# Graph attention without an attention matrix: rows sorted by q, running sums, one gathered row per output

**Trace summary.** The page is one execution under the profiler, slowest core; times in us unless marked ns, Lnnn a source line. Parts: engine busy times, 40 slices in busy tenths (PEclk is TensorE's granted clock), DMA queues, the critical chain, the costliest instruction groups (busy, mean ns, idle before and its releaser), DMA issues.

```text
span 2084.6 us, 33464 instructions
## 1 busy us (share of the span) xinstructions
PE 2033.4 (98%) x12400; PEld 1302.1 (62%) x12400; DVE 1672.0 (80%) x2585; ACT 1225.6 (59%) x1437; POOL 84.9 (4%) x298
## 2 busy tenths in 40 slices
PE   3899999999999999999999999999999999999998
PEld 3754666655666656666656666556666556666553
DVE  6879888888788887888887878887878887888862
ACT  2456555665565665565665566665566665556642
POOL 1000000000000000000000000000000000000000
PEclk8999999999999999999999999999999999999999
DMA  4031223221223221222212222312232212222111
GB/s 162 21 112 41 102 92 111 101 89 62 101 91 111 101 75 67 107 94 110 102 61 80 93 108 101 111 45 97 91 111 101 108 44 101 91 111 101 71 42 71
DMA packets 61870, 186.94 MB, mean 90 GB/s; under 512 B 20113, under 2 KB 20113, under 8 KB 57745
## 3 DMA queue, kind: packets, MB, share of 16 engines
q1 hardware_dynamic: 59968, 186.02, 24.2%
q10 hardware_dynamic: 1872, 0.53, 0.2%
HBM read 119.02 MB, written 67.50 MB: 89 GB/s over the span
## 4 chain that ended last, share of the span: by engine, by line
PE 90%; DVE 6%; DMA 1%; ACT 1%; issue 1%; POOL 0%; ACTq 0%; DVEq 0%; POOLq 0%
PE psO L710 59%; PE psY L696 31%; DVE unused L550 2%; DVE att_f L570 1%; DVE att_sb L575 1%; DMA att_sb<-in_L_gnn_wk_dram 1%; DVE stats L450 1%; DMA rows<-ab_rows 0%; DVE y_sb L527 0%; PE psO L733 0%; DVE x_sb L590 0%; ACT rows L348 0%; DVE h_sb L472 0%; ACT rows L350 0%; DVE qmax L535 0%
## 5 line engine op out<-in xcount | busy, mean ns | idle before, releaser
L710 PE MATMUL psO<-att_sb,y_sb 128*128 128x512 f16 x6144 | 1333.8, 379 | 6.8 <-DVE x_sb L590 4.4
L710 PEld LDWEIGHTS psO<-att_sb,y_sb 128*128 128x128 f16 x6144 | 601.1, 98 | 727.6 <-DVE x_sb L590 6.4
L696 PE MATMUL psY<-w_sb,h_sb 128*128 128x257 f16 x5952 | 676.6, 276 | 4.9 <-DVE y_sb L527 4.7
L696 PEld LDWEIGHTS psY<-w_sb,h_sb 128*128 128x128 f16 x5952 | 670.7, 144 | 13.4 <-DVE y_sb L527 6.2
L550 DVE SCALAR_TENSOR_TENSOR unused<-rows,r_col 128x1024 bf16<-128x1024 f32 x256 | 313.6, 1281 | 53.1 <-ACT rows L350 53.1
L570 DVE SCALAR_TENSOR_TENSOR att_f<-rows,e_col,att_a 128x1024 f32<-128x1024 f32 x256 | 322.0, 1281 | 32.5 <-ACT att_a L361 32.2
L575 DVE TENSOR_TENSOR att_sb<-att_f,att_sb 128x1024 f16<-128x1024 f32 x256 | 311.2, 1225 | 21.6 <-ACT att_sb L366 21.6
L378 ACT ACTIVATE y_sb<-psY 128x514 f16<-128x514 f32 x256 | 153.4, 599 | 286.4 <-PE psY L696 286.1
L366 ACT ACTIVATE att_sb<-att_f 128x1024 f16<-128x1024 f32 x256 | 269.9, 1054 | 69.3 <-DVE att_f L570 59.8
L384 ACT ACTIVATE psO<-psO,bias,out_scale 128x512 f32<-128x512 f32 x256 | 186.1, 736 | 198.9 <-PE psO L710 198.9
L590 DVE TENSOR_TENSOR x_sb<-psO,x_sb 128x512 f32 (+1 forms) x256 | 170.3, 686 | 163.3 <-ACT psO L384 161.7
(11 more groups left out here) (54 smaller groups left out, 271.5 us busy)
## 6 DMA issues: line engine op xcount, KB each, us to landing
x_sb<-in_x_dram SPq DMA_DIRECT2D x128, 512.0 KB, 5.6
out_dram<-x_sb SPq DMA_DIRECT2D x128, 512.0 KB, 3.0
rows<-ab_rows SPq DMA_DIRECT2D x32, 1024.0 KB, 4.7
rows<-q_row SPq DMA_DIRECT2D x32, 512.0 KB, 3.4
att_sb<-in_adj_dram SPq DMA_DIRECT2D x4, 256.0 KB, 6.4
q_row<-qk_col SPq DMA_DIRECT2D x32, 4.0 KB, 1.4
ab_rows<-ab_col SPq DMA_DIRECT2D x32, 8.0 KB, 1.5
att_sb<-in_L_gnn_wq_dram ACTq DMA_DIRECT2D x1, 256.0 KB, 4.5
```

The source lines that it names most:

```text
L696: step = nc.tensor.matmul(psY[:, t % 2, j, 0:WB], h_of(b)[:, hp, c, t:N:NT], w_sb[:, wp, c, j * WB:(j + 1) * WB], start=(c == 0 and n == 0 ...
L710: step = nc.tensor.matmul(psO[:, g % OB, :], y_sb[:, par, yp, t, o * P:(o + 1) * P], att_sb[:, par, ap, t, half * MH:(half + 1) * MH], sta ...
```

**Old kernel.**

| | before |
|---|---|
| timed, median of three runs | 2085.74 us |
| span of the profiled execution | 2084.6 us |
| TensorE busy | 2033.4 us (98%) |
| VectorE busy | 1672.0 us (80%) |
| ScalarE busy | 1225.6 us (59%) |
| GpSimd busy | 84.9 us (4%) |
| DMA | 186.94 MB, mean 90 GB/s |
| chain that ended last | PE 90%, DVE 6% |

**Computes.**

```python
h = jnp.maximum(_layernorm(x, axis=-1), 0.0)              # x: 32 x 512 x 1024 fp32
q = jnp.einsum('c,bcn->bn', wq, h)
k = jnp.einsum('c,bcn->bn', wk, h)
scores = q[:, None, :] + k[:, :, None]
scores = jnp.where(scores > 0, scores, 0.01 * scores)     # leaky relu
att = jax.nn.softmax(scores, axis=-1)                     # 1024 x 1024 per batch
agg = jnp.einsum('bcn,bmn->bcm', h, att)
out = jnp.einsum('oc,bcm->bom', adj, agg) + bm[None, :, None]
return x + jax.nn.relu(out)
```

**Patch.** A score is q of a column plus k of a row, and the leaky relu has only two pieces. For an output row with k, the columns with q > -k take one exponential, and the rest the other, so two sums over the columns sorted by q, cut at one place, replace the row of attention weights. The new kernel does this per batch:

- y is kept in fp32 with q, k and two weights u1, u2 beside it (yst). VectorE counts for each column how many have larger q (its rank), and GpSimd scatters the rows of 2064 bytes to DRAM (ysort) by that rank, in eight indirect DMAs. ScalarE counts by Sign where each output row cuts the sorted order.
- The sorted rows come back, eight consecutive ones on each partition (tb, one buffer). TensorE forms, in fp32, each partition's starting sums with triangle matrices weighted by u1 and u2 (on GpSimd); VectorE runs the sums on along the eight rows in each of the two directions.
- The sums go to DRAM as a table of 1025 rows of 4128 bytes, and GpSimd gathers one row per output row, in eight indirect DMAs. ScalarE and VectorE combine its two halves, TensorE transposes them back in fp32, and bias, relu and x follow as before.

Period k works on batch k+1 (h and y), k (ranks and scatter), k-1 (sums and table) and k-2 (gather and output). The periods are a Python loop, all written out, where the kernel before had a hardware loop.

```diff
+            def load_sorted(b, i):
+                sp.wait_ge(s_scat, 128 * (b + 1))
+                if b >= 1:
+                    sp.wait_ge(s_tabw[i], 16 * b)
+                sp.dma_start(tb[:, 2 * i:2 * i + 2, RW:TW], rows_of(ysort, 0)[:, 2 * i:2 * i + 2, :])\
+                  .then_inc(s_rel[i // 2], 16)
...
+            def scatter(b, h):
...
+                for t in range(4 * h, 4 * h + 4):
+                    nc.gpsimd.indirect_dma_start(ysort, bass.IndirectOffsetOnAxis(ap=rank[:, t:t + 1], axis=0),
+                                                 yst[:, t, :], None).then_inc(s_scat, 16)
...
+            def weighted_triangles(b, h):
+                pool.wait_ge(s_rel[h], 32 * (b + 1))
...
+                    step = nc.gpsimd.tensor_tensor(lu[:, i, 4 * h:4 * h + 4, :], m, u, ALU.mult)
+                step.then_inc(s_lu, 1)
...
+            def gather(b, h):
+                if h == 0:
+                    for i in range(4):
+                        pool.wait_ge(s_tabw[i], 16 * (b + 1))
...
+                for t in range(4 * h, 4 * h + 4):
+                    nc.gpsimd.indirect_dma_start(gat[:, t, :], None, tab[b % 2],
+                                                 bass.IndirectOffsetOnAxis(ap=ri[:, b % 2, t:t + 1], axis=0))\
+                      .then_inc(s_gat[h], 16)
+
+            for k in PERIODS:
+                if is_batch(k):
+                    q_diagonals(k, 0)
+                if is_batch(k):
+                    q_diagonals(k, 1)
+                if is_batch(k - 1):
+                    weighted_triangles(k - 1, 0)
+                    weighted_triangles(k - 1, 1)
+                if is_batch(k - 2):
+                    gather(k - 2, 0)
+                    gather(k - 2, 1)
+                if is_batch(k + 1):
+                    inverse_root(k + 1)
+                if is_batch(k):
+                    scatter(k, 0)
+                    scatter(k, 1)
...
+            def sign(b, t):
...
+                nc.scalar.activation(junk_a[:, t % 2, :], qrow[:, :], ACT.Sign, bias=kcol[:, b % 2, t:t + 1],
+                                     scale=qk_scale[:, 0:1], accum_out=ssum[:, b % 2, t:t + 1]).then_inc(s_sgn, 1)
...
+            def rank_of(b, t):
...
+                nc.vector.scalar_tensor_tensor(junk_d[:, t % 2, :], qrow[:, :], yst[:, t, QC:QC + 1], tie[:, lo:lo + N],
+                                               ALU.subtract, ALU.is_gt, accum_out=rkf[:, t:t + 1]).then_inc(s_rk, 1)
...
+            def combined(b, t):
+                dve.wait_ge(s_tsc, b * NT + t + 1)
+                dve.wait_ge(s_a, 2 * b + t // 4 + 1)
+                nc.vector.scalar_tensor_tensor(gat[:, t, 1:O + 1], gat[:, t, 1:O + 1], aco[:, t:t + 1],
+                                               gat[:, t, RW + 1:RW + O + 1], ALU.mult, ALU.add).then_inc(s_comb, 1)
...
+            def sum_before(b, j):
...
+                    nc.vector.scalar_tensor_tensor(s1, ys, u1, tb[:, j - 1, 0:O + 1], ALU.mult, ALU.add)\
+                      .then_inc(s_ch, 1)
...
+            for k in PERIODS:
+                rb, hb, ob, cb = k, k + 1, k - 2, k - 1
...
+                if R:
...
+                    q_and_k(rb)
+                    for t in range(4):
+                        rank_of(rb, t)
+                if H:
                     for o in range(CT):
+                        h_lo(hb, o)
+                if CC:
+                    small_steps(cb)
+                if OO:
+                    denominators(ob, 0)
+                    for t in range(4):
+                        combined(ob, t)
+                if R:
+                    for t in range(4, NT):
+                        rank_of(rb, t)
+                if OO:
+                    denominators(ob, 1)
+                    for t in range(4, NT):
+                        combined(ob, t)
+                for i in range(NT):
+                    if CC:
+                        sums(cb, i)
+                    if OO:
+                        add(ob, i)
+                if is_batch(k + 2):
+                    layer_stats(k + 2)
...
+            def seeds(b):
...
+                for h in range(2):
+                    pe.wait_ge(s_lu, 2 * b + h + 1)
+                    for j in range(4 * h, 4 * h + 4):
+                        for i in range(2):
+                            step = nc.tensor.matmul(psC[:, i, :], lu[:, i, j, :], tb[:, j, RW + 1:RW + O + 1],
+                                                    start=(j == 0), stop=(j == NT - 1))
+                step.then_inc(s_C, 1)
```

More of the change, by code:

```diff
@@ L48, in preln_graph_attention_kernel @@
     CT, OT, NT = C // P, O // P, N // P
[L49 to L53, removed]
+    XS = 4
     WC = O + 2
     WB = WC // 2
+    GROUPS = 2 * OT
     EPS = 1e-5
     SLOPE = 0.01
-    ATT_SCALE = 2.0 ** 15
-    Z_CAP = 80.0
     MIN_SCALE = 2.0 ** -120
     EXPONENT_BITS = 0x7F800000
-    q_dram = nc.dram_tensor("q_row", [N], f32).ap()
-    ab_dram = nc.dram_tensor("ab_rows", [2, N], f32).ap()
+    Z_CAP = 40.0
+    RW = O + 4
+    QC, U2C, U1C = O + 1, O + 2, O + 3
+    TW = 2 * RW
+    TIE = -(2.0 ** -60)
+    ysort = nc.dram_tensor("ysort", [N, RW], f32).ap()
+    tab = [nc.dram_tensor(f"tab{i}", [N + 1, TW], f32).ap() for i in range(2)]
     ctx = ExitStack()
@@ L97, in preln_graph_attention_kernel @@
         rs3 = sb("rs3", [P, CT], f32)
[L98 to L104, removed]
+        kcol = sb("kcol", [P, 2, NT], f32)
+        qmax = sb("qmax", [P, 1], f32)
+        nb = sb("nb", [P, 2, 2], f32)
+        zcol = sb("zcol", [P, 2, NT], f32)
+        rcol = sb("rcol", [P, 4, NT], f32)
+        rkf = sb("rkf", [P, NT], f32)
+        rank = sb("rank", [P, NT], u32)
+        ssum = sb("ssum", [P, 2, NT], f32)
+        ri = sb("ri", [P, 2, NT], u32)
+        dcol = sb("dcol", [P, 2], f32)
+        nu2 = sb("nu2", [P, NT], f32)
+        d1 = sb("d1", [P, NT], f32)
         den = sb("den", [P, NT], f32)
-        rden = sb("rden", [P, NT], f32)
-        ab_col = sb("ab_col", [P, 2, NT], f32)
+        bco = sb("bco", [P, NT], f32)
+        aco = sb("aco", [P, NT], f32)
         bias = sb("bias", [P, OT], f32)
@@ L116, in preln_graph_attention_kernel @@
         at = 2 * OT * C + 2 * C
[L117 to L126, removed]
+        qk_w = prep[:, at:at + 2 * CT].rearrange("p (j c) -> p j c", j=2)
+        qk_ws = prep[:, at + 8:at + 8 + 2 * CT].rearrange("p (j c) -> p j c", j=2)
+        amax = prep[:, at + 16:at + 22]
+        amax_g = prep[:, at + 24:at + 30]
+        pow2 = prep[:, at + 32:at + 38]
+        inv2 = prep[:, at + 40:at + 46]
+        zero_row = prep[0:1, at + 48:at + 48 + RW]
         psY = ctx.enter_context(nc.psum_tensor("psY", [P, 2, 2, 512], f32))
-        psO = ctx.enter_context(nc.psum_tensor("psO", [P, OB, MH], f32))
-        x_loaded = [[sem(f"x_loaded{o}_{p}") for p in range(2)] for o in range(CT)]
+        psC = ctx.enter_context(nc.psum_tensor("psC", [P, 2, 512], f32))
+        psT = ctx.enter_context(nc.psum_tensor("psT", [P, 2, 512], f32))
+        x_loaded = [[sem(f"x_loaded{o}_{i}") for i in range(XS)] for o in range(CT)]
         x_stored = [sem(f"x_stored{o}") for o in range(OT)]
@@ L151, in preln_graph_attention_kernel @@
         s_ydone = sem("y_done")
[L152 to L170, removed]
+        s_ev = sem("y_row_ready")
+        s_qd = sem("q_diagonals_ready")
+        s_qb = sem("q_spread")
+        s_qrow = sem("q_row_ready")
+        s_kc = sem("k_column_ready")
+        s_qm = sem("qmax_ready")
+        s_nb = sem("minus_qmax_ready")
+        s_z = sem("z_ready")
+        s_r = sem("r_ready")
+        s_u = sem("weights_ready")
+        s_rk = sem("rank_counted")
+        s_rank = sem("rank_ready")
+        s_sgn = sem("signs_summed")
+        s_ri = sem("table_row_ready")
+        s_scat = sem("rows_sorted")
+        s_rel = [sem(f"sorted_loaded{h}") for h in range(2)]
+        s_lu = sem("weighted_triangles_ready")
+        s_D = sem("weight_seeds_done")
+        s_C = sem("seeds_done")
+        s_Dr = sem("weight_seeds_summed")
+        s_nu = sem("minus_u2_ready")
+        s_r0 = sem("row0_ready")
+        s_ch = sem("sum_row_ready")
+        s_tabw = [sem(f"table_written{i}") for i in range(4)]
+        s_row0 = sem("row0_written")
+        s_gat = [sem(f"gathered{h}") for h in range(2)]
+        s_dn = sem("den_step")
+        s_den = sem("b_ready")
+        s_a = sem("a_ready")
+        s_tsc = sem("second_scaled")
+        s_comb = sem("combined")
+        s_T = sem("transposed")
         s_relu = sem("relu_ready")
@@ L175, in preln_graph_attention_kernel, with is_batch, before_done, after_done @@
         block = ctx.enter_context(nc.Block())
[L177 to L218, removed]
+        def is_batch(b):
+            return 0 <= b < NB
+        PERIODS = range(-2, NB + 2)
+        def before_done(b, j):
+            return b * 2 * NT + max(1, 2 * j)
+        def after_done(b, j):
+            return b * 2 * NT + min(2 * j + 3, 2 * NT)
+        def rows_of(dram, first):
```

(178 more changed lines are left out.)

596 lines of the change are left out of this document (238 added, 358 removed).

**Forecast.** The prediction took a loop through the single table buffer to bound the kernel: 47 us, stretched by queueing to 54 us a period. 32 x 54 + 115 = 1843 us; it predicted 1840 us, range 1640 to 2090.

**After the run.** Change in run time: +30.6%.

The changed kernel takes 2724.82 us (median of four runs, 2723.5 to 2725.64), the kernel before 2085.8 us beside it: a ratio of 1.3062, 95% interval 1.3044 to 1.3081. It is 639 us slower.

A forecast was written before the change was run, and what follows sets the result against it.

The forecast's parts named there:

- The work of each engine: Busy time per batch in the new kernel: TensorE 45 us, VectorE 45, ScalarE some 37, DMA at least 46.
- no engine alone fills 65 us: Steady state: no single engine fills the old 65 us batch, so a loop should set the period.
- The feared cost of an indirect DMA: On GpSimd, unpriced by any row: over 2 us for each of 16 a batch would bring the period to 66 us.
- the loop that was to set the period: Last table write through sorted load, gathers, sums and adds, with a single table buffer: 47 us, stretched to 54 us.
- triangles: Weighted triangles in the loop, after the last sorted load: 3 us.
- gathers: Eight gathers behind the triangles on GpSimd: 4.2 MB, 11.5 us at full rate, 14 with landing.
- combination: Combination in the loop, after the gathers: 4 us.
- sums and adds: VectorE's sums and adds in the loop: 24 x 0.69 = 16.5 us.
- queueing: With DMA nearly full at the same time, queueing was expected to stretch the loop from 47 to 54 us.
- table write and sorted load: In the loop: last table write of 1 MB, 4.7 us, then last sorted load, about 4 us.
- The rival that was named for a slower kernel: Slow indirect DMAs on GpSimd delay sums and next sorted load: period 66 us, 2227 us; chance of slower 0.19.
- Filling and draining: Filling and draining the deeper pipeline, added once to the 32 periods: about 115 us.

The follow-up runs named there:

- the reordered kernel: Against the changed kernel, only order on ScalarE, VectorE and TensorE: ranks together, combination, sums and adds before y rows, h between, transposes back before y products; 2091.41 us.

**Why the prediction was wrong.**

The main cause of the slowdown is the order of the work in the engines' queues. It closes the four stages of a period into one ring, so that most of their work runs one after the other and not side by side: 83 us a period against 65.2 in the kernel before. With only the order changed on ScalarE, VectorE and TensorE, the same instructions and the same 543 MB took 2091.4 us instead of 2724.8 (the reordered kernel, below); the kernel before takes 2085.6 beside it.

Point by point, the forecast was 1840 us, in a range of 1640 to 2090.

- The work of each engine was sized well. TensorE was put at 45 us a batch, VectorE at 45, ScalarE at 37, DMA at 46 or more. A window of 82.5 us, just under a period of the changed kernel, shows 50.9, 46.2, 36.6 and 45.4 (a DMA share of 0.55). TensorE's excess goes with a granted clock of 0.79; in the reordered kernel it is 45.5 at 0.89. That no engine alone fills 65 us was right.
- The feared cost of an indirect DMA was not the cause. GpSimd spends 1.0 to 1.1 us on one, well under the 2 us at which the forecast would have turned. Rows of them do stand on the ring: 10.1 us for eight gathers, 5.0 for the last four scatters.
- The step that failed is the loop that was to set the period. It held the last table write, the sorted load, triangles, gathers, combination, sums and adds, put at 47 us (the terms add up to 46) and stretched to 54 by queueing. These links took 54.5 us in the changed kernel: 17.8 for table write and sorted load, 2.1 for the triangles, 10.1 for the gathers, 7.6 for scaling and combination, and 16.9 for sums and adds. So the 54 was about right for what it counted. But besides the gathers behind the triangles, and the adds between the sums, it counted only links of the data. It put at nothing the other 28.5 us that program order sets into the same ring: after the gathers the inverse root of another batch (3.3 us) and its h (11.1 us), and then, between the two halves of the combination, four ranks, four scatters, their landing and ScalarE's first copies of y with a sign count (14.1 us). From the last gather's start to the end of the combination it was 37.2 us in the changed kernel and 11.4 us in the reordered one.
- Within the loop one term was too small: table write and sorted load were put at 4.7 + 4 us and took 17.8, of which the 7 us allowed for queueing cover most. x loads and stores crowd into the same stretch, at a DMA share of 0.94. With these, about a quarter of the bytes, taken out, the kernel took 2515.5 us, 6.5 us a period less. That is a third of the size of the effect of order, 19.8 us a period (633 us by 32). That the other terms came out near the measured sum is in part luck: the gathers were put at 14 and took 10.1, the combination at 4 and took 7.6.
- The rival that was named for a slower kernel, 2227 us by a period of 66 us, pointed the right way and had a mechanism near the real one (the gathers delay the sums, and these the next sorted load), but not the links that made it large.
- Filling and draining was put at 115 us, without a row behind it. Taken as the time less 32 periods, it is 117 us in the reordered kernel and 66 in the changed one.

In the reordered kernel the links of the forecast's loop still fill a period of 61.7 us, not 54: 18.3 from the last add to the last triangles, 22.7 from there to the end of the combination, 20.7 for the sums and adds, with VectorE's part of h now between them. A second loop, from the last copy of y through q and TensorE's starting sums to the combination, runs beside it; which of the two sets that period is not shown. Either way 2091 us is still just outside the forecast's range.

Mending one link at a time gave less than that link's length. All ranks together ahead of h gave 2454.0 us, the inverse root ahead of the gathers 2532.7, both together 2515.8. With all of the scaling moved ahead of ScalarE's wait for the scatter too it was 2522.6: the wait of VectorE turned up again, 10.2 us long, before the first add, where the queue held sums that were ready to run. The Trainium skill, PSUM — Partial Sum Buffer, section "Engine vs sequencer instructions", says that the queues of ScalarE, VectorE and GpSimd are strict first-in, first-out; this trace agrees, with those 10.2 us. What stays open is how the 633 us divide among the moves of the last run, and whether a better order would make the change faster than the kernel before; as it was tried it is 0.3% slower.

**What to carry to other kernels.**

When a change replaces one full engine by a pipeline of stages over several batches, sum the loop along each engine's program order, not only along the data: every instruction that stands ahead of a link in its queue belongs to the loop, whichever batch it works for. A mean share (DMA at 0.53, no engine over 60%) says nothing against a bound: here DMA was nearly full for 30 of 83 us and a third busy in the rest, and both belonged to one ring. Before the bytes are blamed, reorder with the bytes unchanged, and expect the wait to turn up elsewhere until every path of the ring is cut.

**What the runs showed of the hardware.**

GpSimd's small steps slowed down beside VectorE's rank counts. A 128x4 step of the inverse root (GpSimd's chain of small steps for the layer norm), other than its power, took 0.20 us with VectorE idle, and up to 1.13 us beside rank counts of 1.28 us, in two runs that put the inverse root ahead of the gathers. The Trainium skill, SBUF — State Buffer, section "SBUF: two separate sides", says that a VectorE operation with two SBUF inputs and a GpSimd operation that reads SBUF exclude each other for a whole instruction. The trace agrees in one direction: a rank count has two such inputs, and a step that began during a count ended just behind it (a count at 1332.93 us of one span, the step beside it at 1332.99). That VectorE waits in turn is not shown: the counts took 1.28 us with these steps beside them and without.

TensorE's granted clock was low behind a gap of the ring. These windows of the changed kernel are the first y product after an idle time of 10.8 us, and some products a little later:

```profile
1301.95:1307.00 5.05, 5.05 (x24) 3.56 (x25) 2.75 (x6) 5.05 (x8) 0.00 (x0) 0.50 0.00 0
1308.20:1315.00 6.80, 6.71 (x61) 5.83 (x59) 6.65 (x11) 5.67 (x10) 1.23 (x1) 1.00 0.43 172
```

At 0.50, which is 1.2 GHz, 24 products took 5.34 us; at 1.00, 2.4 GHz, they took 2.84 to 2.85. So this gap cost TensorE twice: the idle time, and a slow start behind it.
